# A fused graph attention and mixture-of-experts kernel: other work at the joints between its stages

### What does this kernel compute?

```python
def gnn(H, W_lin, W_val, a, W_out, adj, src, dst):          # 256 edges, 4 heads
    Xq = (H @ W_lin.T).reshape(bt, n, h, dh)
    Xv = (H @ W_val.T).reshape(bt, n, h, dh)
    e = einsum('behd,hd->beh', leaky_relu(Xq[:, src] + Xq[:, dst], 0.2), a)
    e = e + log(adj[src, dst] + 1e-8)[None, :, None]
    attn = softmax of e over the edges that share a source
    Y = segment_sum(attn[..., None] * Xv[:, dst], src, n)
    return Y @ W_out.T

def ffn(x, Wr, br, W1, b1, W2, b2, gamma, beta):            # 8 experts, top 2
    logits = mean(x, axis=1) @ Wr + br                      # one row a graph
    r = softmax(logits)
    load = r.sum(axis=0) * 256
    r = softmax(r * where(load > capacity, capacity / load, 1.0))
    top_w, top_i = top_k(r, 2); top_w = softmax(top_w)
    y = sum over the two experts e: top_w * (gelu(x @ W1[e] + b1[e]) @ W2[e] + b2[e])
    return layer_norm(y + x, gamma, beta)

x  = x + gnn(layernorm(x), ..., adj, src, dst)              # x: (32, 256, 128)
out = x + ffn(layernorm(x), ...)
```

### What was edited?

The change touches four joints. In the head, VectorE compares the edge keys ahead of the first statistics and leaves those of the second pair for later; TensorE's product with the adjacency matrix moves behind the one-hot products, and the 4 unread products at the start become 10. At the end of the first stage the last two pairs go by graph; the logits get the log of the adjacency added by a matmul; the softmax drops its two masks by `is_last`, and divides by Ln and Exp on ScalarE in place of a reciprocal; some of the late edge values move behind it. At the end of the second stage ScalarE normalises pairs 11 to 13 alone and GpSimd pairs 14 and 15; the router's sums of pairs 13, 14 and 15 come from x1, rstd and shift by matmul (`sum_rows`), and these pairs' transposes go into the routing. The third stage finishes its last two pairs graph by graph, with a store for each graph. Every engine's loop of the second stage but GpSimd's is written out in full or in part. The core of the diff:

```diff
@@ sync: adj is loaded after nets and the second x pair; the last two pairs leave by graph @@
-    with sp.Fori(0, NP) as n:
+    with sp.Fori(0, NP - 2) as n:
         sp.wait_ge(result_ready, n + 1)
         sp.dma_start(out[bass.ds(n * G, G)].rearrange("b (p c) d -> p b (c d)", p=P),
                      cut(x_sb, n, T * D).rearrange("p (b k) -> p b k", b=G)).then_inc(result_stored, 16)
-    sp.wait_ge(result_stored, 16 * NP)
+    for b in range(B - 2 * G, B):
+        sp.wait_ge(result_ready, NP - 2 + b - (B - 2 * G) + 1)
+        sp.dma_start(out[b].rearrange("(p c) d -> p (c d)", p=P),
+                     cut(x_sb, b, C * D)).then_inc(result_stored, 16)
+    sp.wait_ge(result_stored, 16 * (NP - 2 + 2 * G))
...
@@ gpsimd: w1's low parts in 8 cuts; the last pairs have slots of their own; u of the last two @@
-        if not isinstance(n, int) or n >= 2:
+        if not isinstance(n, int) or 2 <= n < OWN:
             pool.wait_ge(u_act_ready, n - 1)
             pool.wait_ge(u_dve_ready, n - 1)
         layer_norm_shift(pool, n, s, NP, shift2_ready)
...
+    for n in range(NP - LAST + 1, NP):
+        pool.wait_ge(shift2_ready, n + 1)
+        for t in range(T):
+            last = nc.gpsimd.tensor_scalar(cut(u, n, T * D, t * D, D), cut(x_sb, n, T * D, t * D, D),
+                                           cut(rstd, slot(n), T, t, 1), cut(shift, slot(n), T, t, 1),
+                                           ALU.mult, ALU.add)
+        last.then_inc(u_pool_ready, 1)
...
@@ scalar: softmax by Ln and Exp; late pairs' u and uT @@
+    act.wait_ge(softmax_steps, SM_SUMS)
+    nc.scalar.activation(scan[:], seg_sum[:], ACT.Ln).then_inc(exp_ready, 1)
+    act.wait_ge(softmax_steps, SM_SCALED)
+    nc.scalar.activation(attn[:], seg_sum[:], ACT.Exp).then_inc(attn_ready, 1)
...
+    copy_y(NP - 1, 1)
+    scaled(NP - 5, 1, 0)
+    copy_u(NP - 7, 1)
+    scaled(NP - 4, slot(NP - 4), 0)
+    copy_u(NP - 6, 0)
+    copy_u(NP - 5, 1)
+    copy_u(NP - 4, 0)
+    scaled(NP - 3, slot(NP - 3), 0)
...
+    for n in range(NP - LAST, NP):
+        act.wait_ge(u_turned, n + 1)
+        nc.scalar.copy(cut(uT_sb, n, G * N), banks[n - (NP - LAST) + 1]).then_inc(uT_ready, 1)
...
@@ vector: head @@
+    dve.wait_ge(prep_steps, 3)
+    for k in range(K):
+        chain(nc.vector.tensor_scalar(cut(before, k, E), key_row[:], key_col[:, k:k + 1], None,
+                                      ALU.is_lt), prep_steps, prep, False)
     dve.wait_ge(x_first, 16)
     statistics(cut(x_sb, 0, T * D), 0)
     dve.wait_ge(stats_ready, 1)
     means(0)
-    dve.wait_ge(prep_steps, 3)
-    for k in range(K):
-        chain(nc.vector.tensor_scalar(cut(before, k, E), key_row[:], key_col[:, k:k + 1], None,
-                                      ALU.is_lt), prep_steps, prep, k == K - 1)
+    dve.wait_ge(prep_steps, prep[0])
     chain(nc.vector.tensor_reduce(rank[:], before[:].rearrange("p (k e) -> p k e", k=K),
-                                  AX.X, ALU.add), prep_steps, prep, False)
-    dve.wait_ge(x_in[0], 16)
-    statistics(cut(x_sb, 1, T * D), 1)
...
@@ vector: softmax @@
-    dve.wait_ge(logits_ready, NP)
-    dve.wait_ge(log_adj_ready, 1)
-    for k in range(K):
-        chain(nc.vector.tensor_scalar(
-            cut(logits_e, k, ROWS).rearrange("p (b h) -> p b h", h=H),
-            raw_logits[:].rearrange("p (b k h) -> p k b h", k=K, h=H)[:, k],
-            log_adj[:, k:k + 1], None, ALU.add), softmax_steps, sm, False)
-    assert sm[0] == SM_LOGITS
     dve.wait_ge(softmax_turned, 1)
     dve.wait_ge(hots_ready, 2)
     logits = banks[5][0:ROWS, 0:E]
     chain(nc.vector.tensor_tensor_scan(scan[:], start_low[0:ROWS], logits, LOW, ALU.add, ALU.max),
           softmax_steps, sm)
-    chain(nc.vector.tensor_tensor(at_last[:], scan[:], is_last[0:ROWS], ALU.mult), softmax_steps, sm)
-    chain(nc.vector.tensor_tensor_scan(seg_max[:, ::-1], same[0:ROWS, E:0:-1], at_last[:, ::-1], 0.0,
-                                       ALU.mult, ALU.add), softmax_steps, sm)
+    chain(nc.vector.tensor_tensor_scan(seg_max[:, ::-1], end_low[0:ROWS, ::-1], scan[:, ::-1], LOW,
+                                       ALU.add, ALU.max), softmax_steps, sm)
     chain(nc.vector.tensor_tensor(shifted[:], logits, seg_max[:], ALU.subtract), softmax_steps, sm, False)
     assert sm[0] == SM_SHIFTED
     dve.wait_ge(exp_ready, 1)
     chain(nc.vector.tensor_tensor_scan(scan[:], same[0:ROWS, 0:E], expo[:], 0.0, ALU.mult, ALU.add),
           softmax_steps, sm)
-    chain(nc.vector.tensor_tensor(at_last[:], scan[:], is_last[0:ROWS], ALU.mult), softmax_steps, sm)
-    chain(nc.vector.tensor_tensor_scan(seg_sum[:, ::-1], same[0:ROWS, E:0:-1], at_last[:, ::-1], 0.0,
-                                       ALU.mult, ALU.add), softmax_steps, sm)
-    chain(nc.vector.reciprocal(scan[:], seg_sum[:]), softmax_steps, sm)
-    chain(nc.vector.tensor_tensor(attn[:], expo[:], scan[:], ALU.mult), softmax_steps, sm, False)
-    assert sm[0] == SM_ATTN
+    chain(nc.vector.tensor_tensor_scan(seg_sum[:, ::-1], same[0:ROWS, E:0:-1], scan[:, ::-1], 0.0,
+                                       ALU.mult, ALU.max), softmax_steps, sm, False)
+    assert sm[0] == SM_SUMS
+    dve.wait_ge(exp_ready, 2)
+    chain(nc.vector.tensor_tensor(seg_sum[:], shifted[:], scan[:], ALU.subtract), softmax_steps, sm, False)
+    assert sm[0] == SM_SCALED
...
@@ vector: end of the second stage @@
+    x1_means(NP - 4)
+    add_gnn(NP - 3)
+    x1_statistics(NP - 3)
+    x1_means(NP - 3)
+    scaled(NP - 6, 0)
+    for n in range(NP - 2, NP):
+        add_gnn(n)
+        x1_statistics(n)
+        x1_means(n)
+    dve.wait_ge(usum_ready, 1)
+    nc.vector.tensor_copy(usum[:, B - LAST * G:B], banks[7][:, 0:LAST * G]).then_inc(usum_copied, 1)
...
@@ vector: routing @@
-    chain(nc.vector.tensor_copy(col(12), top_i[:]), routing_steps, rt)
-    chain(nc.vector.tensor_scalar(small[:, 12:12 + TOP], route[:, 12 * X:12 * X + TOP], float(EW),
-                                  float((X - 1) * EW), ALU.mult, ALU.min), routing_steps, rt)
...
+    chain(spread_by_graph(TOP, top_i[:, 0:TOP]), routing_steps, rt, False)
...
@@ vector: end of the kernel @@
+    graph_sum(NP - 2, 0, lambda: scaled_rows(NP - 3, 1))
+    graph_centre(NP - 2, 0)
+    graph_sum(NP - 2, 1, lambda: graph_rows(NP - 2, 0))
+    graph_centre(NP - 2, 1)
+    graph_rows(NP - 2, 1)
+    graph_sum(NP - 1, 0)
+    graph_centre(NP - 1, 0)
+    graph_sum(NP - 1, 1)
+    graph_rows(NP - 1, 0)
+    graph_centre(NP - 1, 1)
+    graph_rows(NP - 1, 1)
...
@@ tensor: head @@
-    stay_warm(4, banks[0])
-    pe.wait_ge(adj_in, 16)
-    pe.wait_ge(source_ready, C)
-    for k in range(K):
-        for c in range(C):
-            last = mm(banks[7][:, k * N:(k + 1) * N], cut(source_of, c, E, k * P, P),
-                      cut(adj_sb, c, N), c == 0, c == C - 1)
-    last.then_inc(adj_rows_ready, 1)
+    stay_warm(10, banks[0])
...
+    pe.wait_ge(adj_in, 16)
+    pe.wait_ge(source_ready, C)
+    for k in range(K):
+        for c in range(C):
+            last = mm(banks[7][:, k * N:(k + 1) * N], cut(source_of, c, E, k * P, P),
+                      cut(adj_sb, c, N), c == 0, c == C - 1)
+    last.then_inc(adj_rows_ready, 1)
...
@@ tensor: end of the first stage, softmax @@
+    gather_graph(NP - 1, 0)
+    linear_graph(NP - 2, 0)
+    linear_graph(NP - 2, 1).then_inc(q_ready, 1)
+    gather_graph(NP - 1, 1)
+    for g in range(G):
+        linear_graph(NP - 1, g).then_inc(q_ready, 1)
...
-        last = nc.tensor.transpose(banks[5][0:ROWS, k * P:(k + 1) * P], cut(logits_e, k, ROWS), ident[:])
+        mm(banks[5][0:ROWS, k * P:(k + 1) * P], cut(raw_logits, k, ROWS), ident[:], True, False)
+        last = mm(banks[5][0:ROWS, k * P:(k + 1) * P], log_adj[:, k:k + 1].to_broadcast([P, ROWS]), ident[:],
+                  False, True)
     last.then_inc(softmax_turned, 1)
...
@@ tensor: second stage, joint, third stage @@
+    def sum_rows(n):
+        s, at = slot(n), (n - (NP - LAST)) * G
+        pe.wait_ge(shift2_ready, n + 1)
+        for c in range(C):
+            mm(banks[7][:, at:at + G], ones[:],
+               cut(shift, s, T).rearrange("p (g c) -> p c g", g=G)[:, c], c == 0, False)
+        for g in range(G):
+            for c in range(C):
+                t = g * C + c
+                last = mm(banks[7][:, at + g:at + g + 1], cut(x_sb, n, T * D, t * D, D),
+                          cut(rstd, s, T, t, 1), False, t == T - 1)
+        return last
...
+    for i in range(1, NP):
+        if i >= 7:
+            turned(i - 7)
+        gather_y(i - 1)
+        if i in (1, 2):
+            late_values(V_SOFTMAX + i, V_SOFTMAX + 1 + i)
+        if i >= 2:
+            project(i - 2)
...
+    gather_y(NP - 1)
+    project(NP - 2)
+    project(NP - 1)
+    turned(NP - 7)
+    turned(NP - 6)
     pe.wait_ge(v_copied, NP)
-    pe.wait_ge(hots_ready, K + 2)
-    def turn(i, r):
-        if isinstance(i, int) and i > NP + 1:
-            stay_warm(2, banks[0])
```

(108 more changed lines are left out.)

556 lines of the change are left out of this document (329 added, 227 removed).

### Where does the old version spend its time?

The page is one execution under the profiler, slowest core; times in us unless marked ns, Lnnn a source line. Parts: engine busy times, 40 slices in busy tenths (PEclk is TensorE's granted clock), DMA queues, the critical chain, the costliest instruction groups (busy, mean ns, idle before and its releaser), DMA issues.

```text
span 262.9 us, 6467 instructions
## 1 busy us (share of the span) xinstructions
PE 240.9 (92%) x1711; PEld 223.4 (85%) x1712; DVE 204.0 (78%) x768; ACT 188.1 (72%) x457; POOL 145.8 (55%) x246
## 2 busy tenths in 40 slices
PE   5789999999989999999958999999999999999930
PEld 3578888888978999999735799999999999999930
DVE  1899999996784899998844327878887888888884
ACT  3499999997371356667863978888888888887400
POOL 3735555554000377766870135777777777777511
PEclk9979999999999999999998979999999999999995
DMA  6996000000000000000000070111111111111111
GB/s 135 332 352 264 1 0 2 0 0 4 0 0 4 0 0 2 0 0 2 2 0 0 5 279 0 42 41 41 40 40 40 40 40 42 48 47 49 47 47 40
DMA packets 10304, 13.34 MB, mean 51 GB/s; under 512 B 904, under 2 KB 9776, under 8 KB 9904
## 3 DMA queue, kind: packets, MB, share of 16 engines
q1 hardware_dynamic: 10288, 13.15, 14.9%
HBM read 8.93 MB, written 4.21 MB: 50 GB/s over the span
## 4 chain that ended last, share of the span: by engine, by line
PE 84%; DVE 8%; POOL 2%; DMA 2%; issue 2%; ACT 0%; DVEq 0%; POOLq 0%; SPq 0%
PE psum L1011 82%; PE psum L1134 2%; DMA edges_row_i<-in_edges_row 2%; POOL rstd L272 2%; DVE stats L287 1%; DVE u L802 1%; DVE x_sb L972 1%; DVE stats L948 1%; DVE psum L936 1%; DVE psum L960 0%; POOL var_eps L270 0%; DVE mean_var L293 0%; DVE part_sum L936 0%; ACT edge_sb L535 0%; DVE w_sel L700 0%
## 5 line engine op out<-in xcount | busy, mean ns | idle before, releaser
L1011 PE MATMUL psum<-w_sb,hT 128*128 x512 | 62.5, 276 | 0.0
L1011 PEld LDWEIGHTS psum<-w_sb,hT 128*128 128x128 f32 x512 | 60.3, 193 | 0.0
L593 ACT ACTIVATE hT<-psum,b_sel 128x256 f32<-128x256 f32 x128 | 50.1, 473 | 14.3 <-PE psum L1011 13.1
L1011 PE MATMUL psum<-z_hi,w_sel 128*128 128x256 f32 x256 | 54.4, 296 | 0.1
L272 POOL TENSOR_TENSOR rstd<-var_eps,minus_half 128x4 f32<-128x4 f32 x48 | 49.3, 1028 | 3.8
L1011 PEld LDWEIGHTS psum<-z_hi,w_sel 128*128 128x128 f32 x256 | 42.5, 193 | 0.6 <-issue 0.4
L278 POOL TENSOR_TENSOR minus_mean<-mean_var,minus_one 128x4 f32<-128x4 f32 x32 | 6.6, 207 | 56.0 <-DVE mean_var L293 55.9
L571 ACT CAST w_sel<-w_parts 128x512 fp32r x64 | 36.7, 636 | 0.6 <-DVE small L898 0.6
L1011 PE MATMUL psum<-z_lo,w_sel 128*128 128x256 f32 x128 | 36.5, 286 | 0.0
L418 POOL TENSOR_TENSOR z_lo<-edge_sb,z_hi 128x512 fp32r<-128x512 f32 x16 | 20.3, 1270 | 25.8 <-ACT z_hi L554 25.8
L1011 PE MATMUL psum<-spread,b_bc 128*128 128x256 f32 x128 | 30.2, 380 | 1.3 <-DVE b_bc L818 1.3
(11 more groups left out here) (159 smaller groups left out, 477.8 us busy)
## 6 DMA issues: line engine op xcount, KB each, us to landing
out_y<-x_sb SPq DMA_DIRECT2D x16, 256.0 KB, 2.1
x_sb<-in_x SPq DMA_DIRECT2D x7, 512.0 KB, 8.8
b_bc<-b_hbm SPq DMA_DIRECT2D x1, 1792.0 KB, 6.4
hT<-in_w SPq DMA_DIRECT2D x1, 1024.0 KB, 7.1
w_sb<-in_w SPq DMA_DIRECT2D x1, 1024.0 KB, 9.0
x_sb<-in_x SPq DMA_DIRECT2D x2, 256.0 KB, 5.1
adj_sb<-in_adj SPq DMA_DIRECT2D x1, 256.0 KB, 5.1
nets_sb<-in_nets SPq DMA_DIRECT2D x1, 192.0 KB, 4.6
```

What stands on the lines that cost most here:

```text
L593: last = nc.scalar.activation(cut(hT, ((s * G + g) * TOP + k) * FC + c, N), banks[2 * g + k][:, c * N:(c + 1) * N], ACT.Gelu, bias=b1_sel[ ...
L1011: return nc.tensor.matmul(out_, lhsT, rhs, start=start, stop=stop)
```

### How fast was the old version?

| what | before |
|---|---|
| time, 3 runs, median (lowest to highest) | 262.56 us (262.24 to 268.2) |
| profiled execution, its own time | 264.7 us |
| its span in the profile | 262.9 us |
| PE busy in the span | 240.9 us (92%) |
| DVE, ACT, POOL busy | 204.0, 188.1, 145.8 us |
| share of the last-ending chain | PE 84%, DVE 8%, POOL 2%, DMA 2%, issue 2% |

### Did it help?

Change in run time: -2.9%.

The changed kernel takes 255.16 us (median of 4 runs, 254.75 to 255.21), against 262.4 us before (4 runs, 261.43 to 268.2). The ratio is 0.9709, with a 95% interval of 0.9645 to 0.9772. The profiled execution took 255.17 us, its span is 253.1 us. The kernel before spreads more than the changed one: its span was 259.6 us where the mean granted clock of TensorE was 0.990, and 263.1 us where it was 0.964. The span of 262.9 us that was read for the prediction belongs to a clock of 0.968; the changed kernel stays at 0.989 to 0.991 in its four runs. In some executions a kernel takes several us longer at a lower granted clock (268.2 us in the kernel before), and the medians of the experiments leave these out.

The account below looks back on a forecast made before the run. The kernel was taken as bound by TensorE inside its stages, with gains only at the joints. Head 1, softmax 2.5, router 4.5 and end 2.3 us sum to 10.3 us; forecast 252.3 us, range 248.5 to 257.

Parts of the forecast that it names:

- Head: Ahead of the first gather: one statistics set, 0.78 us, leaves VectorE's path; the adjacency product may take part back; 1 us.
- Softmax: Masks and reciprocal go, adjacency addition moves to TensorE; chain about 3.5 us shorter, moved edge values still owed; 2.5 us.
- Router: Second to third stage: sums from x1 free the last pairs' work, some 4 us; shorter routing 0.5 us; 4.5 us.
- a danger of the changed kernel: At the first expert products: clock falls and ScalarE's queue delays the router; 4 us net, 258.5 us; within 2%, chance 0.13.
- End: Last two pairs by graph: VectorE starts before the last hidden products end, hiding the 0.80 us scale wait; 2.3 us.

### Why was the prediction right in the main, and where it was wrong?

The measured outcome is 7.2 us less (262.4 to 255.16), and its main cause, as far as the runs show it, is what GpSimd does at the joint between the second and the third stage, 3.4 us. With that whole joint put back the kernel took 259.06 us, 3.9 more than with the change. With everything of it put back except GpSimd's part it took 255.66, 0.5 more. So GpSimd's part alone gives back 3.4 us of the 3.9. That part is three things: no cut of w1 between the last pairs' scales, slots of their own for the last statistics, and the first two splits of uT moved out of the way. In the traces the first two, which were not separated, give 0.9 us up to the first expert product, and the split gives 2.5. The other way round, GpSimd's part put back with the rest of the joint as changed, was not run; so it is not shown that the rest alone would give less.

**Head, predicted 1 us: right in size, wrong in cause.** With the head put back the kernel took 256.02 us, 0.9 more. The prediction held that a set of statistics, 0.78 us, leaves VectorE's path to the first gather. It did not: it stands between the one-hot products and the copy of their result now, and from VectorE's first instruction to the first gather it is 8.0 us before and after. What moved is VectorE's start, 5.82 us before and 4.30 after, as the row of edges is loaded first. With only these two loads exchanged again it started at 5.07, and the span grew by 0.7 us; why the kernel before starts later still is not shown. The first gathers run at a granted clock of 1.00 in place of 0.62 with the head put back, but that gave nothing that can be seen: from VectorE's start to the end of the first stage it is 61.4 us with the change and 61.5 with the head put back. That the term came out near its size is luck.

**Softmax, predicted 2.5 us: the chain was right in kind, the sum too large.** With only the masks and the reciprocal put back the time was 256.86, 1.7 us more, which is the difference of the passes (0.44 + 0.44 + 2.18 less three passes of 0.45). From the product that turns the adjacency to the first scatter it is 11.9 us before and 9.3 after, 2.6 us less and not the 3.5 that were added up: the subtraction between Ln and Exp was left out, and the first scan still waits 1.27 us. The two traces show the joint as a whole 0.8 us ahead at the sixth scatter (from 1.8 us to 2.6). The first scatter is 4.4 us ahead, and 1.8 us of that go back, since two sets of late edge values of 0.89 us each now stand between the first scatters. The prediction said that TensorE would still owe them, and took off too little.

**Router, predicted 4.5 us: near in size, wrong in cause.** This is the step that failed. The prediction held that taking the last pairs' transposes and sums out of the way of the router gives 4 us, and that ScalarE then becomes the limit. Put back alone, this costs 0.5 us, and ScalarE has no part in the changed kernel's chain from the last scatter to the router's product. What is shown to give the time is GpSimd, whose part of the change the prediction did not name. The cuts of w1, two of 0.46 us between the last scales, held the last scale back by 1.1 us (0.9 with the split at its new place), and the split of uT, a 128x512 subtraction, ran beside VectorE's last normalising and made it 1.74 us in place of 0.60. The trace of the kernel before had both in plain sight:

```profile
131.47 0.45 POOL L408 TENSOR_TENSOR w_parts<-hT,w_parts  x1
...
133.72 1.74 DVE L802 TENSOR_SCALAR u<-x_sb,rstd,shift 128x128 f32<-128x128 f32 x2 [1.45 <-POOL shift L281]
134.11 2.49 POOL L418 TENSOR_TENSOR z_lo<-edge_sb,z_hi 128x512 fp32r<-128x512 f32 x2
...
137.37 2.93 PE L1011 MATMUL psum<-count_row,ones 128*128 128x256 f32 x6
```

In the kernel with the joint put back VectorE's second tile ended when GpSimd's first subtraction did (132.6 and 132.5 us). With only the split at its new place, and the cuts and slots still as before, the normalising took 0.71 us and the first expert product came 2.5 us earlier.

The Trainium skill, page "SBUF — State Buffer", section "Who interferes with whom", says that a VectorE instruction in a two-port mode and a GpSimd instruction exclude each other for the whole length of the one that holds the shared ports. The trace agrees: VectorE's second tile took 1.30 us beside a subtraction of 1.27 us, and both tiles took 0.60 us alone. In which mode the instruction ran no trace shows.

**The clock, not predicted as a gain.** A wait of TensorE cost more than its length. With the joint put back, TensorE was busy 0.12 us of 1.70 and then 0.63 us of 1.70 ahead of the router's product, then ran at a granted clock of 0.52, which is the lower level of 1.2 GHz for nearly all of 3.0 us; the unread products took 2.93 us in place of 1.56, and the router's next product stood behind them. Moving the split alone brought the clock there to 1.00. The Trainium skill, page "TensorE: Matmul & The Clock Gate", section "What's actually happening", has two clock levels and a release by activity; the traces agree, with 0.52 and 1.00 on the same instructions. A second fall, in the first expert products of the second pair, is in the trace of the kernel before and costs 1.5 us there; the changed kernel's trace has neither. The prediction named a fall of the clock only as a danger of the changed kernel. It was the kernel before that suffered from it: its spans go from 259.6 us at a mean clock of 0.990 to 263.1 at 0.964, and the changed one's four stay between 252.7 and 253.2.

**End, predicted 2.3 us: right in kind, smaller.** With the last two pairs finished together again the kernel took 256.79 us, 1.6 more, of which the span shows 0.7. VectorE is busy for 6.3 us behind TensorE's last product in both kernels; only its waits shrank.

**The sum, 10.3 predicted, 7.2 measured.** The size is off by 3.1 us, and most of that is the base. The prediction was worked out from a trace of an execution of 264.7 us, while the median was 262.4, so what the clock had cost in that execution was in the trace but not in the median. Against that same trace the changed kernel's span is 9.8 us shorter: 1.8 us up to the end of the first stage, 0.8 at the softmax, 0.4 inside the second stage, 6.0 at the router's joint and 0.8 behind it, where 1, 2.5, 4.5 and 2.3 were predicted. Against an execution of the kernel before at an equal clock it is 6.5 us shorter (259.6 against 253.1). The four undone parts (0.9, 1.7, 3.9, 1.6) add up to 8.1, which is 0.9 more than the whole; the medians of the kernel before differ by nearly as much from session to session. The two steps less in the routing, the end of the first stage by graph and the microsecond outside the span at the end stay unseparated. The time fell inside the range, but two of the four terms have another cause than the one given, and a router's term too small by 1.5 us made up for a softmax and an end too large, so the hit is in part luck.

### What carries over to other kernels?

Before a joint is rebuilt, look at every engine's own queue at that place, also at work that has nothing to do with the joint: here moving GpSimd's background cuts and one 128x512 subtraction away from the last pairs gave 3.4 of 7.2 us, and the new way to form the sums, on top of that, 0.5. An instruction that takes three times as long as its usual mean is a sign of a neighbour, and such a delay can be paid twice, when TensorE's wait lets the clock fall and unread products then stand in front of a needed one. Work that is moved off a path may land on a later piece of the same path, so measure from one fixed point to the other: here 8.0 us stayed 8.0. When the execution behind the trace is slower than the median, take the excess off before adding up gains.

### What did the runs show of the hardware that was not expected?

- VectorE's scaling of two 128x128 float32 tiles took 1.74 us beside GpSimd's 128x512 subtraction and 0.60 us without it.
- In one kernel and on one core, falls of TensorE's granted clock come and go from run to run: 256.55 us at a mean of 0.988, 258.12 to 258.19 at 0.983 or 0.984.
- Six unread 128x256 products took 1.56 us at full clock and 2.93 us at a granted clock of 0.52.
- A reciprocal of 128x256 float32 took 1.75 us on VectorE, and Ln or Exp of as much 0.42 us each on ScalarE.
- Of the two small loads of the edges, the order with the broadcast row first let VectorE start between 4.26 and 4.35 us in six traces, and the other order at 5.07, 5.57 and 5.82 us in three.
